# An extra wait ahead of every third row dispatch on GpSimd, in a recurrent block with routed experts

**Profile.** How to read it: one execution, slowest core, us unless ns; L and a number is a source line. 1 busy time by engine, 2 the same in 40 slices (tenths; PEclk the granted TensorE clock), 3 DMA queues, 4 the chain that set the end, 5 groups by cost and what they waited for, 6 DMA issues and landing times.

```text
span 352.5 us, 6016 instructions
## 1 busy us (share of the span) xinstructions
PE 303.8 (86%) x1532; PEld 203.8 (58%) x1532; DVE 254.2 (72%) x635; ACT 242.5 (69%) x518; POOL 201.5 (57%) x243
## 2 busy tenths in 40 slices
PE   0799999999899499996968599999999998999810
PEld 0457767666566165554644376776676675667510
DVE  7499999999997487798333267777877876687730
ACT  2799999999856266956653467778778776677410
POOL 3987444431377717776577226655655655656571
PEclk9999999999989879996998899999999999999975
DMA  8989996930033683337944105565566464532000
GB/s 240 301 363 455 427 419 261 400 139 0 19 143 137 225 314 139 137 139 231 405 162 162 68 15 149 164 175 133 179 176 168 145 174 121 152 113 75 17 0 1
DMA packets 27984, 63.82 MB, mean 181 GB/s; under 512 B 3701, under 2 KB 22784, under 8 KB 27056
## 3 DMA queue, kind: packets, MB, share of 16 engines
q1 hardware_dynamic: 20880, 45.78, 38.4%
q0 software_dynamic: 6784, 17.06, 13.1%
q10 hardware_dynamic: 288, 0.60, 0.6%
HBM read 29.52 MB, written 35.21 MB: 184 GB/s over the span
## 4 chain that ended last, share of the span: by engine, by line
PE 72%; ACT 7%; issue 7%; POOL 4%; another core or an unknown queue 3%; DVE 3%; DMA 1%; POOLq 0%; DVEq 0%; ACTq 0%
PE p_u L978 20%; PE p_u L906 19%; PE p_s L1003 10%; PE p_s L917 7%; PE p_sh L990 5%; PE p_lg L887 4%; PE p_sh L926 3%; PE p_xt L954 3%; POOL out L343 2%; PE p_xt L874 2%; DMA arena<-in_x 1%; ACT rec L409 1%; ACT rec L416 1%; POOL arena L299 1%
## 5 line engine op out<-in xcount | busy, mean ns | idle before, releaser
L343 POOL DMA_INDIRECT out<-arena x84 | 84.1, 1001 | 64.9 <-issue 39.2
L906 PE MATMUL p_u<-xT,w_front 128*128 128x512 f32 x192 | 96.3, 632 | 9.8 <-ACT silu_s L424 7.8
L337 POOL DMA_INDIRECT slots<-arena,pos x64 | 69.4, 1084 | 36.4 <-issue 17.1
L978 PE MATMUL p_u<-arena 128*128 x168 | 81.9, 611 | 0.0
L782 DVE TENSOR_TENSOR rec<-p_u,rec 128x512 f32<-128x512 f32 x42 | 29.1, 692 | 47.0 <-ACT rec L460 32.5
L1003 PEld LDWEIGHTS p_s<-arena,rec 128*128 128x128 f32 x336 | 43.3, 191 | 30.0 <-issue 30.0
L906 PEld LDWEIGHTS p_u<-xT,w_front 128*128 128x128 f32 x192 | 35.2, 201 | 43.6 <-issue 42.2
L1003 PE MATMUL p_s<-arena,rec 128*128 x336 | 45.2, 278 | 7.8 <-issue 4.0
L466 ACT ACTIVATE rec<-p_sh 128x512 f32<-128x512 f32 x42 | 25.1, 598 | 25.5 <-PE p_sh L990 17.0
L978 PEld LDWEIGHTS p_u<-arena 128*128 128x128 f32 x168 | 29.7, 197 | 21.2 <-issue 21.2
L545 DVE TENSOR_TENSOR_SCAN rec<-rec 128x512 f32<-128x512 f32 x32 | 39.8, 1245 | 1.1
(11 more groups left out here) (130 smaller groups left out, 436.9 us busy)
## 6 DMA issues: line engine op xcount, KB each, us to landing
slots<-arena SPq DMA_DIRECT2D x4, 4116.0 KB, 27.2
arena<-slots SPq DMA_DIRECT2D x42, 392.0 KB
arena<-in_W_lines SPq DMA_DIRECT2D x2, 2304.0 KB, 11.3
arena<-in_x SPq DMA_DIRECT2D x16, 256.0 KB, 5.3
arena<-in_W_lines SPq DMA_DIRECT2D x1, 3072.0 KB, 12.9
out<-arena POOLq DMA_INDIRECT x84
slots<-arena,pos POOLq DMA_INDIRECT x64
w_front<-in_W_front ACTq DMA_DIRECT2D x1, 392.0 KB, 3.5
```

Source lines behind the costliest of these rows:

```text
L337: pool.indirect_dma_start(slots, index, xrow[:, t], None).then_inc(s_disp[t % WINDOW], 16)
L343: pool.indirect_dma_start(out, index, xg[:, n % RX, h, X], None, bounds_check=T - 1, oob_is_err=False)\
L906: nc.tensor.matmul(p_u[:, n % 4], w_front[:, UPS[q]:UPS[q] + P], xT[:, c % XB], start=True, stop=True)\
L978: last = nc.tensor.matmul(p_u[:, n % 2 * 2 + h], xsT[:, n % 2, h * P:(h + 1) * P], w_lines[:, bass.DynSlice(line_at[2 * n + h], 4 * P)], s ...
```

**Old kernel.**

- median time: 355.82 us (3 runs, 353.84 to 356.36)
- the profiled execution's own time: 354.3 us
- its span: 352.5 us
- mean granted TensorE clock: 0.948 of full speed
- TensorE matmul busy: 303.8 us (86%)
- VectorE busy: 254.2 us (72%)
- ScalarE busy: 242.5 us (69%)
- GpSimd busy: 201.5 us (57%)
- dispatches on GpSimd (L337): 64, 1084 ns mean, 69.4 us
- output stores on GpSimd (L343): 84, 1001 ns mean, 84.1 us
- TensorE's share of the chain that ended last: 72%

**Computes.**

```python
xn = layernorm(x)                                   # (32, 256, 128)
# recurrent layer: hg = xn @ W_hg (128 x 512)
hidden, gate = split(xn @ W_hg)
h = scan along the sequence of  h[t] = (1 - z[t]) * h[t-1] + z[t] * (relu(hidden[t]) + 0.5),  z = sigmoid(gate)
s = h @ W_out                                       # 256 x 128
# experts: one shared, and the best 2 of 16 for each token
shared = (silu(xn @ Sg) * (xn @ Su)) @ Sd
topk_p, topk_i = top_k(softmax(xn @ Wr), 2)
routed = sum over the two: topk_p * ((silu(xn @ Wg[e]) * (xn @ Wu[e])) @ Wd[e])
out = x + s * silu(routed + shared)
```

**Modification.** Dispatches 3, 6, 9, ... 63 wait, besides the wait for the fourth ahead of them, until the dispatch directly ahead has landed. No other instruction is changed.

```diff
 WINDOW = 4
+RUN = 3
 FULL_TILES = 20
@@
             def dispatch(t):
                 if t >= WINDOW:
                     pool.wait_ge(s_disp[t % WINDOW], 16 * (t // WINDOW))
+                if t >= RUN and t % RUN == 0:
+                    pool.wait_ge(s_disp[(t - 1) % WINDOW], 16 * ((t - 1) // WINDOW + 1))
                 index = bass.IndirectOffsetOnAxis(pos[:, t:t + 1], 0)
                 pool.indirect_dma_start(slots, index, xrow[:, t], None).then_inc(s_disp[t % WINDOW], 16)
```

**Outcome.** Slower: a run takes 9.4% more time than it did.

The changed kernel takes 388.43 us (median of 10 runs, 385.9 to 392.33) against 355.73 us for the kernel before (10 runs): ratio 1.094, interval 1.090 to 1.098, so 9.4% slower. Ratios here are taken over the runs of the faster of two states into which executions fall, so they need not be the quotient of the medians.

A forecast was written before the change was run, and what follows sets the result against it. The prediction took TensorE to bound the last 42 pairs, with slack behind GpSimd's dispatches. Pair 10's first matmul coming 14 us late, plus 1 to 2 us for a lower clock, gave 371 us, range 361 to 379.

The forecast's parts named there:

- the path: GpSimd's 64 dispatches: 21 new waits use up their slack, delaying pair 10's first matmul to about 239 us, not 224.8.
- the price of a wait: On GpSimd's dispatches: landing some 2.5 us, each new wait adding about 1.3 to 1.5 us; dispatches end at about 228 us.
- from the landing of pair 10's load to its first matmul: Ahead of pair 10's first matmul: normalising and transposing the loaded rows takes 3 us.
- after pair 10: Lower granted clock after TensorE's pause adds 1 to 2 us; loads every 2.6 us against 3.3 keep delay from growing.
- A step of little weight: Pair 10 reuses pair 0's buffer, so its load waits for two GpSimd output stores (2.6 us) and their landing (2).

**Why the prediction named the right path and far too small a loss.**

**The main cause.** GpSimd issues the 64 row dispatches in program order. The back of the kernel works through 42 pairs of row tiles, and it can't load pair 10 or any pair behind it until all 64 dispatches have landed, which means that their rows are written and signalled. The new waits make GpSimd end its last dispatch at 242.0 us instead of 196.1 us. About 10 us of that delay are hidden; for the rest TensorE stands still, 27.2 us in one piece until pair 10's load has landed, and works more slowly for some pairs behind that. Three kernels with TensorE's own program unchanged, in which it waited for that load, lie on one line. With each wait moved to the dispatch two ahead the dispatches ended at 216.4 us and the span was 361.7; with the waits in the last 24 dispatches alone, 219.2 and 365.0; with the full change, 242.0 and 389.4. The span is 145 to 147 us longer than the end of the dispatches each time. Taken back to the 352.5 us of the kernel before, that line leaves room until about 206 us, 10 us behind the 196.1 us at which the dispatches end there; this is an extrapolation, as no run of the same chip ended them in between. The variant with the waits in the first 40 dispatches alone lies off the line, by 5 us (221.0 and 372.9): TensorE was held up at pairs 5 to 7 there, and never waited for pair 10's load.

**Right: the path.** The prediction said that the waits use up the slack ahead of pair 10 and that TensorE then pauses until pair 10's load has come through. That is what the trace shows. It forecast 371 us (361 to 379); the kernel took 388.43.

**Wrong: the price of a wait.** The prediction took a landing as 2.5 us and a wait as 1.3 to 1.5 us of added time. The landing was right: the chain of the changed kernel has 2.58 to 2.60 us from the start of a dispatch to its landing where nothing else moves data. What was left out is the restart: 0.71 us pass between the landing and the start of the dispatch that waited for it. So an ordinary wait is an idle gap of 2.37 us instead of 0.30, 2.07 us more and not 1.4. GpSimd's waits for landings sum to 66.0 us in 21 waits, in place of 13.3 us in 6, and the last dispatch ended at 242.0 us where 228 was forecast: 14 us of the miss. That it is landing and restart, and not the wait instruction, was shown by waiting for the dispatch two ahead: the gap fell to 1.1 us and the loss to 7.1 us.

The Trainium skill, page "DMA: Bandwidth & Descriptors", section "Anatomy of one DMA — SWDGE (gpsimd) path", says that a DMA issued by GpSimd takes about 2.0 us plus its bytes over 436 GB/s, most of the fixed part being the confirmation that the last byte has landed. For the 200,704 bytes of a dispatch (128 rows of 392 floats) that gives an estimate of 2.46 us; the trace agrees, with 2.58 us.

**Wrong: from the landing of pair 10's load to its first matmul.** The prediction allowed 3 us for normalising and transposing the rows. It was 6.7 us (249.2 to 255.9). Before pair 10's gate and up matmuls TensorE still had those of pair 9, the down projection of pair 7 and a transpose of pair 8, all held back by program order, and it ran them at a lowered clock: pair 9's gate and up matmuls took 3.62 us against 1.88 for those of pair 8. But the held work isn't the whole reason: with that work done ahead of the wait the first matmul came only 1.3 us earlier and the kernel took 389.2 us, since the transpose of pair 11 ahead of it waited for the next load. Some 3 us of the miss.

**Wrong: after pair 10.** The prediction put 1 to 2 us on a lowered clock after the pause, and took the delay not to grow otherwise. The clock cost about that (1.7 us on pair 9's gate and up matmuls), but ahead of pair 10's. Behind them the delay did grow: pair 10 began 31.1 us late (255.9 against 224.8) and the kernel ended 36.9 us late, so 5.8 us were lost behind it, 4.8 us more than the 1 us that went into the 371. The next two pairs took 5.9 and 4.3 us instead of 3.3 each, 3.7 us together; the other 2 us are slips of under 1 us at later pairs. In the two slow pairs ScalarE has a wait of 3.7 us without a named releaser:

```profile
255.25 0.60 PE L993 MATMUL p_sh<-ident,rec 128*128 128x128 f32 x4
```

```profile
258.89 0.60 ACT L469 ACTIVATE rec<-p_sh 128x512 f32<-128x512 f32 x1 [3.66 <-remote]
```

By the kernel's text this copy waits for TensorE alone, for transposes whose row ends at 255.85 us, so TensorE's signal seems to have come 3 us after its row. Why, and what else makes these pairs slow, was not settled.

The three terms, 14, 3 and 5 us, make the 22 us by which the profiled difference of 36.9 us exceeds the forecast one of 15.

**A step of little weight.** The prediction had pair 10's load wait for output stores queued on GpSimd behind the dispatches. It did, and the chain that ended last runs through such a store; but SyncE waited 50.9 us for the dispatches themselves and only 2.2 us more for the store. What the later stores, queued in the same way, cost the pairs behind was not tried.

**The rival that each wait has its price wherever it stands.** The two groups alone lost 18 us (374.62, the first 40 dispatches) and 9.5 us (365.95, the last 24), nearer to a fixed price for each wait than to my forecasts of 361 to 368 and 355 to 361. Against that price speaks that the same 21 waits cost 7.1 us when they are short. The two groups' losses also fall 5 us short of the 32.7 us of both together, as they would if each group, alone, has the whole slack to itself; but 5 us is little more than the noise. A price for each microsecond of delay fails as well: 36.9 us of span for 45.9 us of delay would make 16.4 us of the 20.4 us of delay in the run with short waits, and 9.2 were measured. A slack of some 10 us taken once fits that run and the one with the last 24 alone. It doesn't account for the run with the first 40 alone, which lost 20.4 us of span for 24.9 us of delay: there ScalarE stood for 8.4 us and twice for 3 us in waits without a named releaser, and pairs 5 and 6 came 15.2 us apart. Why they did stays open. That the slack hides small delays altogether isn't shown by the times: with four waits, on another chip, and dispatches that ended at 202.7 us, no engine waited for pair 10's load, but the ratio of 1.015 (1.002 to 1.028) fits either reading.

**What to carry to other kernels.**

Price a wait for a DMA by the whole round, from issue to landing and on to the restart of the engine that waits; here that was 2.58 and 0.71 us, against 1.27 us from one dispatch to the next. When such waits stand on an engine that works in program order, follow their sum to the first consumer that needs all of it, and count the slack in front of that consumer once. In this kernel the pause cost more than its own length, as the pairs behind it were slower; a stretch of the trace where the consumer starts from empty is the place to read such a cost from.

**What the runs showed of the hardware beyond that.**

The front of the kernel, which the change doesn't touch, became faster. ScalarE ended its last copy of the front at 183.0 us before and at 168.0 us in the changed kernel. Most of the 15 us may be two waits of ScalarE at one line in the kernel before, 12.6 us together, with no releaser in the trace; the longer one lies around the load of the line weights, as its timeline shows:

```profile
121.12 0.60 ACT L424 ACTIVATE silu_s<-p_u 128x512 f32<-128x512 f32 x1 [7.86 <-remote]
```

In the changed kernel both are missing. The gain was worth nothing, since the rows came later still. Its cause isn't known: the trace names no releaser, and no run isolated it.

A landing took longer while other transfers moved. With nothing else moving it took 2.58 us from the start of the dispatch; beside the pair loads the chain of the changed kernel shows 5.76 and 6.20 us, and beside the load of the line weights GpSimd stood idle for 9.57 us ahead of a dispatch.

TensorE's clock fell in the pause ahead of pair 10. The windows of the changed kernel (us, then busy time and instructions of PE, PEld, DVE, ACT and POOL, the granted clock, DMA share, GB/s):

```profile
205.00:222.00 17.00, 17.00 (x96) 12.01 (x96) 12.72 (x30) 11.97 (x29) 8.60 (x9) 1.00 0.28 105
223.00:250.00 27.00, 0.00 (x0) 0.00 (x0) 0.00 (x0) 0.74 (x2) 15.50 (x16) 0.58 0.29 101
250.00:256.00 6.00, 5.81 (x21) 3.75 (x22) 3.56 (x8) 3.46 (x9) 4.72 (x5) 0.61 0.67 188
256.00:262.00 6.00, 3.87 (x20) 2.33 (x19) 1.54 (x5) 1.96 (x5) 3.18 (x4) 1.00 0.65 184
```

After 27 us without a matmul the 6 us that follow have a mean granted clock of 0.61, most of it at the lower level of 1.2 GHz, and from 256 us it is full again. The gate and up matmuls of that stretch took 1.74 us longer than those ahead of the pause.
